# The order of TensorE's work within a step of causal attention: the product with the values before the scores

## The edit

In TensorE's loop over the steps, the call that makes the scores of the step moves from ahead of the transposes of the maxima and the product with the values to behind them. The order on the other engines, the buffers and the semaphores are as before.

```diff
--- before.py
+++ after.py
@@ -579,8 +579,6 @@
                     rank(b)
                 for b in at_step(L_STEP, s):
                     logits(b)
-                if s < NU:
-                    scores(s)
                 for b in range(NP2):
                     if s == last(b) + 1:
                         transpose_max(b)
@@ -588,6 +586,8 @@
                         spread_max(b)
                 if s in PV_AT:
                     weigh_values(PV_AT[s])
+                if s < NU:
+                    scores(s)
 
             nc.tensor.matmul(ps_count, ones_h[:], base_row[:, 0], start=True, stop=False)
             nc.tensor.matmul(ps_count, ones_h[:], cums[:, 1], start=False, stop=False)
```

## The program it belongs to

```python
# x: (1, 4096, 256) f32; 8 experts, hidden width 512, top 2
x = x + attention(layernorm(x))     # one head, causal, width 256, then Wo
x = x + moe(layernorm(x))

def attention(x):
    Q, K, V = x @ Wq.T, x @ Wk.T, x @ Wv.T
    scores = einsum('bqd,bkd->bqk', Q, K) / sqrt(256)
    scores = where(tril, scores, -inf)
    return einsum('bqk,bkd->bqd', softmax(scores), V) @ Wo.T
# moe: logits = x @ Wg; top 2 of softmax, renormalised; per expert relu(x @ W1 + b1) @ W2 + b2
```

## Where the time went without the edit

| what | value |
|---|---|
| time, median of 3 runs | 823.64 us (821.97 to 824.48) |
| the profiled execution's own time | 823.14 us |
| its span in the profile | 821.3 us |
| mean granted TensorE clock | 0.965 of full speed |
| busy: PE (TensorE matmul), DVE (VectorE), ACT (ScalarE), POOL (GpSimd) | 745.4, 557.3, 411.9, 328.7 us |
| chain that ended last: PE, DVE, ACT | 75%, 9%, 3% of the span |
| low parts, L845, 128x512 | 136, mean 672 ns |
| high parts of the probabilities, L706, 128x512 | 136, mean 606 ns |
| copies of scores, L690, 128x512 | 136, mean 573 ns |

### Its profile

How to read it: one execution, slowest core, us unless ns; L and a number is a source line. 1 busy time by engine, 2 the same in 40 slices (tenths; PEclk the granted TensorE clock), 3 DMA queues, 4 the chain that set the end, 5 groups by cost and what they waited for, 6 DMA issues and landing times.

```text
span 821.3 us, 18539 instructions
## 1 busy us (share of the span) xinstructions
PE 745.4 (91%) x5695; PEld 709.2 (86%) x5696; DVE 557.3 (68%) x1320; ACT 411.9 (50%) x802; POOL 328.7 (40%) x525
## 2 busy tenths in 40 slices
PE   6988969999998999999999996817999999999995
PEld 5888969999998999999999996716999988899984
DVE  4676657777767676777676786656666666666663
ACT  4564446655645565656565775442333333333332
POOL 6115556536432333232222232430444444444444
PEclk9999989999999999999999998957999999999998
DMA  6011112111201001010100334542444444444443
GB/s 225 21 52 34 34 64 72 41 59 40 67 14 52 27 28 52 1 54 1 52 2 27 128 130 166 184 152 58 72 75 76 77 77 72 75 72 76 77 73 38
DMA packets 46113, 55.44 MB, mean 67 GB/s; under 512 B 4832, under 2 KB 41440, under 8 KB 45792
## 3 DMA queue, kind: packets, MB, share of 16 engines
q1 hardware_dynamic: 31360, 34.64, 14.1%
q0 software_dynamic: 13568, 18.90, 12.6%
q10 hardware_dynamic: 1120, 1.06, 0.4%
HBM read 30.43 MB, written 24.15 MB: 66 GB/s over the span
## 4 chain that ended last, share of the span: by engine, by line
PE 75%; DVE 9%; POOL 5%; issue 4%; ACT 3%; DMA 2%; POOLq 0%; DVEq 0%; SPq 0%; ACTq 0%
PE ps L416 46%; PE ps L503 7%; PE ps L507 7%; PE ps L505 6%; PE ps L627 4%; POOL xg_rows L1258 2%; PE ps L603 2%; DVE ring_lo L845 2%; DVE x L932 1%; PE ps L528 1%; DVE stat L936 1%; DVE ring L915 1%; DVE pair_max L888 1%; ACT p_hi L706 1%; PE ps L517 1%
## 5 line engine op out<-in xcount | busy, mean ns | idle before, releaser
L503 PE MATMUL ps<-v_hi,p_hi 128*128 128x258 f32 x528 | 156.2, 296 | 20.5 <-DVE ring_lo L845 20.2
L1282 POOL DMA_INDIRECT out<-y_sb,xf x71 | 110.5, 1557 | 153.7 <-ACT y_sb L816 120.2
L416 PE MATMUL ps<-q_hi,xt_hi 128*128 128x256 f32 (+1 forms) x544 | 157.5, 290 | 0.0
L416 PE MATMUL ps<-q_lo,xt_hi 128*128 128x256 f32 (+1 forms) x544 | 154.1, 283 | 0.0
L416 PE MATMUL ps<-q_hi,xt_lo 128*128 128x256 f32 (+1 forms) x544 | 154.0, 283 | 0.0
L507 PE MATMUL ps<-v_hi,ring_lo 128*128 128x258 f32 x528 | 150.8, 286 | 0.0
L505 PE MATMUL ps<-v_lo,p_hi 128*128 128x256 f32 x528 | 150.0, 284 | 0.0
L503 PEld LDWEIGHTS ps<-v_hi,p_hi 128*128 128x128 f32 x528 | 101.5, 192 | 24.7 <-issue 19.4
L845 DVE TENSOR_TENSOR ring_lo<-ring,p_hi 128x512 fp32r<-128x512 f32 (+1 forms) x136 | 91.4, 672 | 40.8 <-ACT p_hi L706 40.4
L690 ACT COPY ring<-ps 128x512 f32<-128x512 f32 (+1 forms) x136 | 77.9, 573 | 58.9 <-PE ps L416 58.8
L416 PEld LDWEIGHTS ps<-q_lo,xt_hi 128*128 128x128 f32 x544 | 104.4, 192 | 0.0
(11 more groups left out here) (178 smaller groups left out, 1664.8 us busy)
## 6 DMA issues: line engine op xcount, KB each, us to landing
xf<-xg_rows SPq DMA_DIRECT2D x71, 130.0 KB, 2.4
w_lo<-in_L_ffn_W SPq DMA_DIRECT2D x16, 512.0 KB, 4.0
x_res<-in_L_attn_in_features SPq DMA_DIRECT2D x16, 256.0 KB, 2.9
out<-x SPq DMA_DIRECT2D x16, 256.0 KB, 2.2
ring<-in_L_attn_in_features SPq DMA_DIRECT2D x8, 256.0 KB, 3.4
b_sb<-in_L_ffn_b SPq DMA_DIRECT2D x1, 2048.0 KB, 7.1
x_early<-in_L_attn_in_features SPq DMA_DIRECT2D x6, 256.0 KB, 5.9
out<-y_sb,xf POOLq DMA_INDIRECT x71, 3.8
```

What stands on the lines that cost most here:

```text
L416: ins = nc.tensor.matmul(dst, a, b, start=start and k == 0, stop=stop and k == n - 1, skip_group_check=not check)
L503: nc.tensor.matmul(ps_o[:, j], hi, v_hi[:, kt], start=i == 0 and n == 0, stop=False, skip_group_check=True)
L1282: G.indirect_dma_start(out=out, out_offset=bass.IndirectOffsetOnAxis(ap=xf[:, u, C_TOK:C_TOK + 1].bitcast(U32), axis=0), in_=y_sb[:, u], i ...
```

## Timing with the edit

Run time went up by 11.6%.

The changed kernel takes 918.79 us (median of 4 runs, 914.11 to 923.53) against 822.81 us before (4 runs): 1.116 times the time, 95% interval 1.108 to 1.125. That is 96 us slower. The profiled execution took 923.24 us, its span is 921.4 us; it lies at the slow end of the four, so what is read from its trace adds up to a little more than the 96 us.

A forecast was written before the change was run, and what follows sets the result against it. The prediction took TensorE to set the pace, with lost cover as stalls: 59 us large blocks, 10 weight splits, 10 early blocks, 1 drain, 80 less some 8 merging, about 72 us, giving 896 us, 8 in 10 between 864 and 925.

The forecast's parts named there:

- TensorE sets the pace and only loses cover: Attention steps: TensorE takes 2.88 us a step, no instruction is added or removed, only the cover for other engines' work shrinks.
- The prediction's way to a faster kernel: Product issued earlier frees ring slots and the p_hi buffer 1.44 us sooner; 818 us if stalls hid; faster given 0.03.
- The transposed maxima: End of a block's scores: the transpose follows directly and TensorE waits about 1.9 us for the maximum, 15 times.
- The first product of a block waits 2.65 us for the accumulator: Start of a new block: nothing covers VectorE freeing the accumulator after the scores, so 2.65 us, 15 times.
- Extras of 0.2 to 1.8 us in other steps: Steps with routing, normalisation or weight splits on VectorE or ScalarE: the product stalls by 0.2 to 1.8 us.
- the 0.8 us foretold: Each of the eleven large blocks: about 0.8 us of stalls for extra work on VectorE or ScalarE.
- weight splits: Last block: seven weight splits as extra work stall TensorE, 10 us in the sum.
- The sum, 72 us: Whole kernel: 80 us of added stalls less some 8 of merging, about 72 us slower.
- foretold 59: Eleven large blocks: 1.9 + 2.65 + about 0.8 us each, 59 us together.
- the 8 for merging: Deduction of some 8 us from the 80 us sum, new waits partly merging with the 19.8 us already waited.
- the early ones: Small early blocks: 10 us more, since they wait already and new waits partly merge with existing ones.
- the drain: The drain: 1 us more in the sum.

## Afterwards

### Why the prediction was right in direction and where its sum was off

The forecast was 896 us (864 to 925), slower; it took 919 us. The main cause of the 96 us: TensorE works in order, and ScalarE and VectorE make the probabilities for a product behind their work on the scores of two steps earlier. From the end of those scores to that product TensorE had two products and two rounds of scores to do before (5.76 us); with the product ahead of the scores it has one of each (2.88 us). In ordinary steps that still suffices; where VectorE or ScalarE has anything extra, TensorE stops, 62.2 us in all, and after many of these stops it runs at half clock for some microseconds, another 37.9 us (both from the profiled run, which is 100.1 us longer). With the product moved and the first transpose of the maxima behind it, ahead of the scores, the kernel took 902.85 us against 825.08, 78 us more, so the product's place makes most of the loss. With the transposes of the maxima alone moved it took 836.21, 11 us more. The changed kernel, with both moved, is 94 us above the same 825.08 us (and 96 us above the 822.81 us measured beside it).

- **TensorE sets the pace and only loses cover.** Right. Its idle time grew by 62.2 us, by as much as its waits for VectorE's low parts (20.2 to 59.3 us) and the block's maximum (5.4 to 28.5 us) did. VectorE and ScalarE were busy as long as before (557.3 and 411.8 us). The prediction's way to a faster kernel, that the product issued earlier frees a buffer sooner, is seen in the trace but paid nothing: from 60 us to the last block's maximum (at 490 and 588 us) ScalarE's high parts had waited 10.9 us for products before and did not wait for them after, while TensorE's waits for low parts in the same stretch grew from 13.2 to 51.9 us.
- **The transposed maxima: 1.9 us a block.** Right in size for the large blocks: 1.96 us in each of the blocks 11 to 14. Over all blocks these waits grew by 23.1 us, where 1.9 us 15 times is 28.5, as two of the fifteen blocks do not wait and some waited before. The prediction also said that the product covers this in the kernel before. It is the product and the next step's scores, 2.88 us. With the transposes alone moved, the product remained as cover and the wait was 0.54 us.
- **The first product of a block waits 2.65 us for the accumulator.** The mechanism failed, the size was near. The wait is 3.23 us, and it is for the low part of the block's first probabilities (ready at 537.56 us), not for the accumulator (free at 535.49 us). The prediction stopped at the accumulator and missed what VectorE does between it and that low part, the statistics of the output and a subtraction, 2.07 us to the end of the low part. It also missed that one step between two blocks has no product but still its scores, so that 1.44 us of cover remain (and 4.32 us, not 2.88, stood there before). The two errors have opposite signs; that 2.65 came near 3.23 is luck. With the statistics put behind the low part, the wait was 2.21 us. The prediction's own row of TensorE's waits named the low part, and in the kernel before the first product of block 14 waited 0.59 us for it.
- **Extras of 0.2 to 1.8 us in other steps.** Right in kind. Between the maxima of blocks 13 and 14 one other step waits, 0.70 us, against the 0.8 us foretold. The steps of block 15 with weight splits and routing were foretold at 10 us; five of them wait, 6.0 us together. The block's idle time grew by 10.6 us only with its maximum and the first product of block 14, which wait in it too.
- **The sum, 72 us, had only idle time in it.** Measured idle time grew by 62 us: 48.5 in the large blocks (foretold 59, less a part of the 8 for merging), 3.2 in the early ones (foretold 10), 10.6 in the last, nothing in the drain. Of the 48.5, about 25 us are at the first products of blocks 4 to 13 (12.3 us before, 37.3 after), 17 at the maxima (2.4 and 19.1) and 5 at products of other steps (0.3 and 5.4). The term left out was TensorE's clock: the prediction priced each matmul at 0.12 us throughout. After the waits of 1.96 and 3.23 us at the maximum and the first product of block 14 the granted clock was 0.50, and the 5,695 matmuls of the kernel had 37.9 us more busy time. Filling the waits with 498 useless matmuls brought the mean granted clock from 0.928 to 0.965 and the time down by about 18 us, which shows that the slow matmuls follow from the waits. The Trainium skill, "TensorE: Matmul & The Clock Gate", section "HAM oscillation — how this bites in real kernels", describes a kernel in which TensorE comes back from every wait for a DMA at half clock. Here the waits are for VectorE, and the trace agrees in part: all five waits of 3.23 us in the changed kernel were followed by half clock (19 matmul starts in 2 us before one of them, 11 after it), but only four of the six of 1.96 us, and none of the waits of 0.56 to 0.76 us.

From the maximum of block 13 to that of block 14 the books close: this took 54.50 us against 45.33 before. Its waits sum to 5.89 us (1.96, 3.23, 0.70) against 0.58, and its matmuls were busy 3.84 us longer (48.59 against 44.75).

What stays open: why the first products of blocks 4, 7 and 9 wait longer (6.8, 3.9 and 4.9 us) than those of the other blocks up to 14 (2.8 to 3.2 us), and why the wait of block 9 stayed as it was with the statistics moved (5.0 us) where the others shortened. These were not taken apart.

### What to carry to other kernels

In a software pipeline, the order of two calls on the engine that sets the pace is a matter of cover: write down, for each wait, what that engine does between the producer's input and the consumer, and count it in its own time. Include steps that lack one of the calls, and all that stands ahead of the producer on its own engine. Price each new wait of TensorE of 2 us or more above its length: here 62 us of waits brought 38 us of slower matmuls. Here, a wait that stayed was cheaper with useless matmuls in it than empty.

### What the runs showed of the hardware that was not expected

A wait of 1.96 us was followed by half clock (12 matmuls in the 2 us from 524 us, at 0.50), although TensorE had worked without a break for 15 us before. But waits of the same length did not all do this. TensorE behind two of them in the changed kernel, at the maxima of blocks 12 and 13:

```profile
417.76 0.44 PE L479 MATMUL ps<-ident,block_max 128*128 128x128 f32 x2 [1.96 <-DVE block_max L897]
...
419.71 0.28 PE L416 MATMUL ps<-q_hi,xt_lo 128*128 128x256 f32 x1
...
467.82 0.44 PE L479 MATMUL ps<-ident,block_max 128*128 128x128 f32 x2 [1.96 <-DVE block_max L897]
...
470.16 0.41 PE L416 MATMUL ps<-q_hi,xt_hi 128*128 128x256 f32 x1
```

About 2 us behind the first wait a matmul takes 0.28 us, at full clock; behind the second it takes 0.41 us, at half clock. Of the six waits of 1.96 us in that trace four were followed by half clock, and in the kernel with the product moved and the first transpose behind it one wait of 3.23 us, at 419 us, was not. Why one and not the other is not shown. The changed kernel's runs ranged from 914 us at a mean granted clock of 0.943 to 923.5 us at 0.93, the same program on the same data; falls that come after some waits and not after others would give such a spread, but only one of the four runs has a trace, so this is not shown either.
